# Attention-GRU decoder: softmax total by one fp32 matmul, input and state terms behind the score, a new order on VectorE

**Profile.** The page is one execution under the profiler, slowest core; times in us unless marked ns, Lnnn a source line. Parts: engine busy times, 40 slices in busy tenths (PEclk is TensorE's granted clock), DMA queues, the critical chain, the costliest instruction groups (busy, mean ns, idle before and its releaser), DMA issues. The chain is left out here.

```text
span 1126.6 us, 49513 instructions
## 1 busy us (share of the span) xinstructions
PE 990.7 (88%) x17689; PEld 739.6 (66%) x17690; DVE 862.0 (77%) x5541; ACT 616.3 (55%) x2238; POOL 234.7 (21%) x706
## 2 busy tenths in 40 slices
PE   5676549998089999999999999999999999999972
PEld 3555315555057777777777777777777777777751
DVE  4886644444358888888888888888888888888877
ACT  4353113333036666666666666666666666666640
POOL 3443243444511111111111111111111111111111
PEclk8897659999579999999999999999999999999995
DMA  8700411111100000000000000000000000000000
GB/s 289 233 1 1 152 44 29 36 36 32 40 1 1 0 0 0 0 0 0 0 0 0 0 0 0 0 0 0 0 0 0 0 0 0 0 0 0 0 1 19
DMA packets 25440, 25.79 MB, mean 23 GB/s; under 512 B 2365, under 2 KB 18506, under 8 KB 25162
## 3 DMA queue, kind: packets, MB, share of 16 engines
q1 hardware_dynamic: 24394, 23.43, 6.6%
q0 software_dynamic: 1024, 2.10, 0.6%
HBM read 19.88 MB, written 5.64 MB: 23 GB/s over the span
## 5 line engine op out<-in xcount | busy, mean ns | idle before, releaser
L1274 PE MATMUL pair<-enc_gate,ident_bf 128*128 128x384 bf16 x1536 | 296.0, 330 | 0.0
L1248 PE MATMUL pair<-prob,enc_gate 128*128 128x12 bf16 x9216 | 269.5, 173 | 0.0
L1248 PEld LDWEIGHTS pair<-prob,enc_gate 128*128 128x128 bf16 x9216 | 251.0, 96 | 0.0
L1274 PEld LDWEIGHTS pair<-enc_gate,ident_bf 128*128 128x128 bf16 x1536 | 129.6, 98 | 117.9 <-issue 51.9
L1288 ACT ACTIVATE bent<-enc_pre,hp 128x128 f32<-128x128 f32 x512 | 177.5, 394 | 8.4
L1205 POOL TENSOR_TENSOR neg_h<-state,halves 128x4 f32<-128x4 f32 x256 | 50.8, 198 | 629.9 <-DVE state L1390 629.9
L1311 DVE TENSOR_TENSOR prob<-prob 128x16 f32<-128x16 f32 x512 | 89.7, 175 | 85.0 <-ACT prob L1303 76.2
L1323 DVE TENSOR_TENSOR_SCAN arg<-steps,pair 128x24 f32<-128x24 f32 x768 | 127.5, 194 | 8.9
L1303 ACT ACTIVATE prob<-masked,neg_max 128x16 f32<-128x16 f32 x256 | 78.7, 308 | 70.2 <-DVE masked L1382 70.1
L1335 DVE TENSOR_TENSOR args<-enc_pre,hp 128x256 f32<-128x256 f32 x256 | 109.0, 426 | 4.0 <-ACT hp L1285 2.6
L1298 ACT ACTIVATE mix_terms<-new_arg 128x4 f32<-128x4 f32 x256 | 52.9, 207 | 106.8 <-DVE new_arg L1374 106.8
(11 more groups left out here) (238 smaller groups left out, 1716.0 us busy)
## 6 DMA issues: line engine op xcount, KB each, us to landing
W_sb<-in_L_ffn_W_dram SPq DMA_DIRECT2D x8, 1024.0 KB, 9.6
slots_in<-zeros SPq DMA_DIRECT2D x1, 1984.0 KB, 9.5
rows<-slots_in SPq DMA_DIRECT2D x31, 64.0 KB, 1.8
slots_out<-y_out SPq DMA_DIRECT2D x31, 64.0 KB, 1.6
moe_g<-in_L_ffn_gamma_dram SPq DMA_DIRECT2D x1, 1024.0 KB, 11.6
moe_b<-in_L_ffn_beta_dram SPq DMA_DIRECT2D x1, 1024.0 KB, 8.7
resid<-in_x_dram SPq DMA_DIRECT2D x1, 512.0 KB, 4.4
ctx_tok<-in_ctx_dram SPq DMA_DIRECT2D x1, 512.0 KB, 5.7
```

The lines of the kernel that those rows point to most:

```text
L1248: last = e.matmul(to, enc_gate[:, g * CHUNKS + q, i, at:at + H], upper(prob[:, g, :, q, :]), start=False, stop=True, skip_group_check=True)
L1274: e.matmul(pair[2 + g][:, HALF + P:2 * HALF], ident_bf[:, :], enc_gate[:, n, 0, :], start=True, stop=True)
```

**Starting point.**

| | before |
|---|---|
| median of 3 runs (lowest to highest) | 1126.54 us (1125.34 to 1159.03) |
| the profiled execution's own time, and its span | 1128.26 us, 1126.6 us |
| one half in the loop (start of a state scan to the next, 700.16 to 703.13) | 2.97 us |
| busy in 560 to 740 us: PE, VectorE, ScalarE | 180.00, 155.60, 120.75 of 180 us |
| granted TensorE clock in 560 to 740 us | 1.00 |

**Task.**

```python
def step(h, x_t):                       # h: 8 x 128, 128 steps
    hid = jnp.broadcast_to(h[:, None, :], (Bn, Sn, Hn))
    combined = jnp.concatenate([hid, enc_hiddens], axis=2)
    score = jnp.tanh(jnp.einsum('bsk,kh->bsh', combined, W_att))
    score = jnp.einsum('bsh,h->bs', score, V_att[:, 0])
    attn = jax.nn.softmax(score, axis=-1)
    context = jnp.einsum('bs,bsh->bh', attn, enc_hiddens)
    inp = jnp.concatenate([x_t, context], axis=1)
    gz, gr, gh = jnp.split(inp @ Wi + b, 3, axis=1)
    rz, rr, rh = jnp.split(h @ Uh, 3, axis=1)
    z = jax.nn.sigmoid(gz + rz)
    r = jax.nn.sigmoid(gr + rr)
    hh = jnp.tanh(gh + r * rh)
    h_new = z * h + (1.0 - z) * hh
    return (h_new, h_new)
```

**Modification.** The total of the probabilities is taken from the exp's fp32 output by one fp32 matmul with 16 columns, where it was a bf16 matmul of the three parts with 48 columns. It no longer waits for the parts. The input and state terms of a group are issued behind its score, a half earlier than before, and four idle matmuls follow them instead of six. On VectorE the sum of the total goes ahead of `args`, `rest_h` goes behind the scans of R and Z, and the old state's term (`mix_terms[..., 1]`, which the state scan reads) goes from ahead of `new_arg` to behind `masked`.

```diff
@@ -91,7 +91,7 @@
         Uh_parts = sb("Uh_parts", [P, PARTS, 3 * H], BF16)
         Uh_rest = sb("Uh_rest", [P, 3 * H])
         Wh_neg = sb("Wh_neg", [P, H])
-        ones_row = sb("ones_row", [P, P], BF16)
+        ones_f = sb("ones_f", [P, P])
         ident_bf = sb("ident_bf", [P, P], BF16)
 
         def upper(t):
@@ -583,7 +583,7 @@
                                 base=0, pattern=[[1, P]], channel_multiplier=-1).then_inc(s_consts, 1)
                 rstd_pool(e)
                 e.tensor_copy(ident_bf[:, :], ident[:, :])
-                e.memset(ones_row[:, :], 1.0)
+                e.memset(ones_f[:, :], 1.0)
 
                 e.wait_ge(s_zeroed, 16)
                 e.wait_ge(s_slot, 1)
@@ -1161,7 +1161,7 @@
 
             hp_ps = [pair[g][:, 0:GB] for g in range(GROUPS)]
             score_ps = [pair[g][:, P:2 * P] for g in range(GROUPS)]
-            total_ps = [pair[g][:, 2 * P:2 * P + PARTS * CHUNKS * GB] for g in range(GROUPS)]
+            total_ps = [pair[g][:, 2 * P:2 * P + CHUNKS * GB] for g in range(GROUPS)]
 
             def gate_bank(bank, at):
                 return bank[:, at:at + GB * TERMS]
@@ -1236,8 +1236,8 @@
                                  start=False, stop=True, skip_group_check=True)
 
                 def prob_total(g, k):
-                    e.wait_ge(s_prob[2], k)
-                    e.matmul(total_ps[g], ones_row[:, :], upper(prob[:, g, :, :, :]).rearrange("p i q b -> p (i q b)"),
+                    e.wait_ge(s_prob[0], k)
+                    e.matmul(total_ps[g], ones_f[:, :], prob[:, g, 0, :, :].rearrange("p q b -> p (q b)"),
                              start=True, stop=True).then_inc(s_total_ps, 1)
 
                 def gate(c, g):
@@ -1262,17 +1262,18 @@
                         previous_state(g, k)
                     if upd:
                         g, t, k = upd
-                        input_and_state_terms(g, t, k)
                         prob_total(g, k)
+                        e.wait_ge(s_prob[2], k)
                         gate(R, g)
                         gate(Z, g)
                         gate(N, g)
                     if att:
                         g, t, k = att
                         score(g, k)
-                        for n in range(6):
+                        input_and_state_terms(g, t, k)
+                        for n in range(4):
                             e.matmul(pair[2 + g][:, HALF + P:2 * HALF], ident_bf[:, :], enc_gate[:, n, 0, :],
-                                     start=True, stop=True)
+                                     start=False, stop=True, skip_group_check=True)
 
                 all_steps(e, half)
 
@@ -1329,6 +1330,9 @@
                         g, t, k = upd
                         prob_part(g, 1, k)
                         prob_part(g, 2, k)
+                        e.wait_ge(s_total_ps, k)
+                        e.tensor_reduce(total[:, g, :], total_ps[g].rearrange("p (n b) -> p b n", b=GB), AX.X,
+                                        ALU.add).then_inc(s_total, 1)
                     if att:
                         g, t, k = att
                         e.wait_ge(s_hp, k)
@@ -1337,14 +1341,8 @@
                                         ALU.add).then_inc(s_args, 1)
                     if upd:
                         g, t, k = upd
-                        e.wait_ge(s_total_ps, k)
-                        e.tensor_reduce(total[:, g, :], total_ps[g].rearrange("p (n b) -> p b n", b=GB), AX.X,
-                                        ALU.add).then_inc(s_total, 1)
                         e.wait_ge(s_total, k)
                         e.reciprocal(steps[:, g, :, PARTS], total[:, g, :]).then_inc(s_inv, 1)
-                        e.wait_ge(s_gate_ps[R], k)
-                        e.tensor_reduce(rest_h[:, g, :], rest_ps[g].rearrange("p (i b) -> p b i", b=GB), AX.X,
-                                        ALU.add).then_inc(s_rest_h, 1)
                     if att:
                         g, t, k = att
                         state_part(g, 1, k)
@@ -1353,6 +1351,9 @@
                         e.wait_ge(s_inv, k)
                         scan_gate(g, R, k)
                         scan_gate(g, Z, k)
+                        e.wait_ge(s_gate_ps[R], k)
+                        e.tensor_reduce(rest_h[:, g, :], rest_ps[g].rearrange("p (i b) -> p b i", b=GB), AX.X,
+                                        ALU.add).then_inc(s_rest_h, 1)
                     if att:
                         g, t, k = att
                         state_part(g, 2, k)
@@ -1365,10 +1366,6 @@
                                                ALU.add, ALU.mult).then_inc(s_reset, 1)
                         e.wait_ge(s_tz, k)
                         e.tensor_scalar(mix_steps[:, g, :, 1], tz[:, g, :], 1.0, None, ALU.subtract).then_inc(s_share, 1)
-                        e.wait_ge(s_tz, k)
-                        e.wait_ge(s_neg_h, k)
-                        e.scalar_tensor_tensor(mix_terms[:, g, :, 1], tz[:, g, :], 1.0, neg_h[:, g, :],
-                                               ALU.add, ALU.mult).then_inc(s_old, 1)
                         e.wait_ge(s_reset, k)
                         e.wait_ge(s_arg[N], k)
                         e.tensor_tensor(new_arg[:, g, :], reset_h[:, g, :], arg[:, g, N, :, TERMS - 1],
@@ -1384,6 +1381,10 @@
                                         ALU.add).then_inc(s_masked, 1)
                     if upd:
                         g, t, k = upd
+                        e.wait_ge(s_tz, k)
+                        e.wait_ge(s_neg_h, k)
+                        e.scalar_tensor_tensor(mix_terms[:, g, :, 1], tz[:, g, :], 1.0, neg_h[:, g, :],
+                                               ALU.add, ALU.mult).then_inc(s_old, 1)
                         e.wait_ge(s_new, k)
                         e.wait_ge(s_old, k)
                         e.wait_ge(s_share, k)
```

**Predicted.** The decoder's 256 halves of about 2.97 us were taken to bound the kernel, VectorE and the attention chain nearly in balance. A tanh 0.25 us later, less slack, gave 36 to 61 us more: 1172 us, 1125 to 1195.

**After the run.** New time over old: 1.0459, so slower.

| | before | after |
|---|---|---|
| median | 1127.62 us | 1177.67 us |
| lowest | 1125.34 us | 1174.98 us |
| ratio, 95% interval | | 1.0459, 1.0431 to 1.0488 |
| mean granted clock of the run nearest the median | 0.932 | 0.922 (and 0.933 at 1176.27 us) |
| halves begun in 760 to 1060 us | 101 | 95 |

The change made the kernel 4.6% slower.

What follows compares the result with a forecast made beforehand.

Steps and rivals of the forecast that it cites:

- The lateness of the state: Decoder half: the state scan waits for the old state's term, so the state comes about 0.2 us later.
- up to 0.1 us of slack: Attention chain: the score is about 0.1 us ahead of its reader, which takes up to 0.1 of 0.25 us.
- The total as a second load on the chain: TensorE and VectorE: fp32 total queues behind the state's matmul, its sum ahead of `args`; `args` about 0.35 us later, tanh 0.25.
- The forecast's subtraction: Each half: 0.25 us less up to 0.1 of slack leaves 0.14 to 0.24 us, times 256: 36 to 61 us.
- The other side: Decoder half: score well early, VectorE alone sets the pace, saving about 0.15 us, for 1090 us; chance of faster 0.17.

**Why the loss was forecast, and which step of the forecast missed.**

- **The main cause.** The kernel became slower because the old state's term was moved to directly ahead of the state scan that reads it. The scan then started 0.32 us behind `masked` (the masked scores, which VectorE writes just ahead of it), where it had started 0.07 us behind it, and the state is the start of the attention chain (state's matmul, `hp`, tanh, score, transpose) that runs through every one of the 256 halves. With that term alone put back the changed kernel took 1120.81 us; with that term alone moved the kernel before took 1175.2 us, against 1177.67 us for the whole change. With the term back in its old place and, in the new place, a copy of the instruction whose result nobody reads, the changed kernel took 1129.61 us: nearly all of the cost is the wait for the result, and little of it the place.
- **The lateness of the state was forecast and shown**, 0.2 us in the forecast and 0.25 us in the traces. The forecast gave the chain up to 0.1 us of slack, as the score was there before its reader, the transpose, started. The time from the state scan to the transpose shrank from 2.48 to 2.40 us, and was 2.40 us too with that term alone moved, so the slack was 0.08 us. The rest, 0.17 us in a half that the trace shows (3.14 against 2.97 us), and 0.19 us as a mean over 300 us, is the loss.
- **The total as a second load on the chain was the step that missed.** The forecast let the fp32 total, with its sum ahead of `args`, add to the lateness of the state: together they were to delay `args` by about 0.35 us and its tanh by about 0.25 us, both counted from `masked`, and the time was worked out from that tanh. `args` did start 0.38 us later against `masked` (1.30 us behind it, where it was 0.92), and its tanh 0.26 us later (1.78 against 1.52 us). But the total has no part in the second figure. With the total and its early sum in place, and the old state's term alone put back, `args` was 0.16 us later and its tanh only 0.02 us (1.54 against 1.52 us). With that term alone moved in the kernel before, which has no fp32 total, the tanh was 0.25 us later (1.77 us). And with the sum alone put back behind `args` the changed kernel stayed at 1174.99 us. The tanh starts 0.60 us behind ScalarE's first tanh in the kernel before and in the changed one, since ScalarE has two other tanhs to do first, and `args` is there by then.
- **That the size held was in part luck.** By the forecast's own terms the state alone, 0.2 us less up to 0.1 us of slack, would have come to 0.1 to 0.2 us a half, or 26 to 51 us. The state was 0.05 us later than forecast and the slack 0.02 us smaller, and this made up for the total, which added nothing. The forecast's subtraction is also off by a little: 0.25 us less 0 to 0.1 us is 0.15 to 0.25 us a half, or 38 to 64 us, and not 0.14 to 0.24 us, or 36 to 61 us. The measured 50 us lie in both.
- **The other side did not come about.** The forecast's other outcome was that the score lands well before its reader, so that VectorE alone sets the pace and saves about 0.15 us a half, for 1090 us. VectorE did gain where the forecast said: the transpose waits for the score now, 0.20 us behind the start of `new_arg`, where it had followed 0.08 us behind. But a gain on VectorE ahead of that wait is not seen in the time. With the old term in its old place, the rest of the change (the total, the terms behind the score, the idle matmuls and `rest_h`) brought 0.7% (ratio 0.9933, 0.9911 to 0.9954). The runs do not tell which of these parts makes that gain.
- **The clock is not the reason.** The kernel before with only the term moved took 1175.2 us at a mean granted clock of 0.934, with all six idle matmuls; the kernel before has 0.932.

**What to carry to other kernels.**

An instruction moved into an idle gap is only cheap if what comes right behind it doesn't read it: its result, and not its issue, is what the reader waits for. Here an operation in that place that nobody reads cost 8.1 us, and one that the next instruction reads 57 us. Before such a move, look whether the next instruction in the queue starts a chain that another engine closes, and keep the last input of that chain early. Two chains that end within 0.1 us of each other must both be followed, for work taken off one shows nothing while the other grows.

**What the runs showed of the hardware.**

On VectorE a 128x4 operation of 0.15 to 0.17 us held up the next one by 0.07 us when that one didn't read its result (903.79 to 903.86), and by 0.24 us when it did, through a semaphore (905.85 to 906.09): the difference of 0.17 us is larger than the 0.07 us at which it issued independent work. The reader started 0.09 us behind the end of what it read (906.00 to 906.09).

The Trainium skill, on the page "VectorE: DVE Perf Modes", section "Rules for kernel authors", advises for chained operations to minimise their count and not the semaphores, as the pipe drains behind each operation regardless. These runs differ from that: with the term directly ahead of the scan that waits for its semaphore the kernel took 1177.67 us, and with a copy that nobody reads in this place, and the term itself further ahead, 1129.61 us, although that is one operation a half more; there the scan started at 903.86, before the copy's end at 903.94. The measurement decides here: the distance between an operation and its reader counted for more than the number of operations.
